# Graph attention on one Trainium2 core: listed rows gathered ahead of direct rows, direct scores summed later, fewer idle products

### Which function is being tuned?

```python
h = maximum(layernorm(x), 0)
s = where(sum(adj, 1) > 0, adj @ h[:, 0], 0)
x = x + relu(h @ w_self.T + s[:, None] * sum(w_neigh, 1))
h = maximum(layernorm(x), 0)
Wh = (h @ W).reshape(n, 4, 64)
e = leaky_relu(sl[:, :, None] + sr.T[None], 0.2)        # sl, sr: Wh times a_l, a_r per head
alpha = softmax(where(adj + eye > 0, e, -inf))
x = x + elu(einsum('nhm,mhd->nhd', alpha, Wh))
```

### What was edited?

The gathers of a pair's lists are issued ahead of its two direct gathers and signal a semaphore of their own, `listed_in`, for which `place` waits. `score_direct` waits for the direct gathers itself and stands behind `score_extra` in VectorE's order; the scatter's wait on `score_step` is adapted to this. TensorE runs 28 unread products before the first pair.

```diff
@@ tensor/gpsimd/vector attention stage
-        self_in, rows_in, pair_out = ([sem(f"{n}{i}") for i in range(RING2)] for n in ("self_in", "rows_in", "pair_out"))
+        self_in, rows_in, listed_in, pair_out = (
+            [sem(f"{n}{i}") for i in range(RING2)] for n in ("self_in", "rows_in", "listed_in", "pair_out"))
...
-            def ask(r, n, dst):
+            def ask(r, n, dst, landed):
...
-                    bounds_check=N - 1, oob_is_err=False).then_inc(rows_in[r], 16)
+                    bounds_check=N - 1, oob_is_err=False).then_inc(landed, 16)
...
+                for n, m in enumerate(range(QUAD_LISTS)[new_lists(r)]):
+                    ask(r, 2 * DIRECT + n, E_of(k, r)[:, m, :], listed_in[r])
                 for a in range(2):
-                    ask(r, a, G[r][:, a, 1, :])
-                for n, m in enumerate(range(QUAD_LISTS)[new_lists(r)]):
-                    ask(r, 2 * DIRECT + n, E_of(k, r)[:, m, :])
+                    ask(r, a, G[r][:, a, 1, :], rows_in[r])
...
-                    pe.wait_ge(score_step, (t - 1) * SCORE + 2)
+                    pe.wait_ge(score_step, (t - 1) * SCORE + 1)
...
-            for _ in range(40):
+            for _ in range(28):
                 nc.tensor.matmul(p_pack[:], pack_w[:, 0, :], pack_w[:, 0:4, :], start=True, stop=True)
...
-                dve.wait_ge(rows_in[r], (k + 1) * (2 * DIRECT + n) * 16)
+                dve.wait_ge(listed_in[r], (k + 1) * n * 16)
...
             def score_direct(k, r):
+                dve.wait_ge(rows_in[r], (k + 1) * 2 * DIRECT * 16)
                 nc.vector.tensor_tensor(sc[r][:, :, :, 0:ROWS], G[r][:, :, :, SR:SR + HEADS].rearrange("p a j h -> p a h j"),
                                         slp[:, two(k, r), :, 0:ROWS], ALU.add).then_inc(score_step, 1)
...
-            run_pairs(dve, (place, 0), (sum_exps, 1), (score_direct, 0), (invert, 1), (add_x, 3), (weights, 1), (weigh_direct, 1),
-                (take_low, 3), (score_extra, 0), (select, 1), (leaky, 0), (collapse, 1),
+            run_pairs(dve, (place, 0), (sum_exps, 1), (invert, 1), (add_x, 3), (weights, 1), (weigh_direct, 1),
+                (take_low, 3), (score_extra, 0), (score_direct, 0), (select, 1), (leaky, 0), (collapse, 1),
                 (weigh_extra, 1), (highest, 0), (shift, 0))
```

More of the change, by code:

```diff
@@ L1149, in place @@
                                         each_slot(E_of(k, r)[:, new, SR:SR + HEADS], EXTRA, n), ALU.mult).then_inc(placed, 1)
-            def score_direct(k, r):
-                nc.vector.tensor_tensor(sc[r][:, :, :, 0:ROWS], G[r][:, :, :, SR:SR + HEADS].rearrange("p a j h -> p a h j"),
-                                        slp[:, two(k, r), :, 0:ROWS], ALU.add).then_inc(score_step, 1)
             def score_extra(k, r):
@@ L1158, in score_extra, with score_direct @@
                                         ).then_inc(score_step, 1)
+            def score_direct(k, r):
+                dve.wait_ge(rows_in[r], (k + 1) * 2 * DIRECT * 16)
+                nc.vector.tensor_tensor(sc[r][:, :, :, 0:ROWS], G[r][:, :, :, SR:SR + HEADS].rearrange("p a j h -> p a h j"),
+                                        slp[:, two(k, r), :, 0:ROWS], ALU.add).then_inc(score_step, 1)
             def leaky(k, r):
```

### What did one profiled run look like?

One profiled execution on the slowest core, in us unless ns is written; L12 is line 12 of the kernel. 1 busy time (PEld: TensorE's weight loads), 2 busy tenths in 40 slices (PEclk: granted clock), 3 DMA queues, 4 the chain that ended last, 5 costly groups with the idle time before them and its releaser, 6 DMA issues.

```text
span 946.3 us, 14424 instructions
## 1 busy us (share of the span) xinstructions
PE 744.3 (79%) x3611; PEld 480.0 (51%) x3612; DVE 704.3 (74%) x2942; ACT 355.0 (38%) x1289; POOL 346.9 (37%) x417
## 2 busy tenths in 40 slices
PE   1276887778677877787887878787797899999997
PEld 1034555544455554454555445454465476666664
DVE  6766777767766777677676777777676589989897
ACT  1022344333433344334333443344335244444442
POOL 1013323232322223223322233223322777777770
PEclk9979899989998989999789998999898799999999
DMA  9999999999999999999999999999931456666662
GB/s 297 410 422 419 419 422 421 423 420 423 423 424 420 421 421 418 418 415 407 413 410 418 406 412 407 418 414 407 413 152 33 125 172 179 185 183 185 176 185 74
DMA packets 67700, 321.99 MB, mean 340 GB/s; under 512 B 12984, under 2 KB 46867, under 8 KB 51232
## 3 DMA queue, kind: packets, MB, share of 16 engines
q1 hardware_dynamic: 44160, 293.88, 76.2%
q0 software_dynamic: 13056, 17.43, 7.6%
q10 hardware_dynamic: 10400, 9.74, 3.1%
HBM read 306.09 MB, written 17.07 MB: 341 GB/s over the span
## 4 chain that ended last, share of the span: by engine, by line
DMA 62%; PE 16%; issue 7%; DVE 6%; POOL 5%; SPq 2%; ACT 1%; POOLq 0%; ACTq 0%; DVEq 0%
DMA big<-in_adj_dram 59%; PE p_pack L733 10%; POOL big L1007 5%; DMA big<-row_table,lists 2%; SPq L269 2%; PE p_u L1070 2%; DMA x_rows<-in_x_dram 1%; PE p_u L1063 1%; PE p_row L1070 1%; PE p_hT L1035 1%; DVE big L1211 1%; PE p_gT L1051 1%; DVE big L1228 1%; DVE big L1221 0%; PE p_row L718 0%
## 5 line engine op out<-in xcount | busy, mean ns | idle before, releaser
L733 PE MATMUL p_pack<-big,pack_w 128*128 128x512 fp8e5 x1024 | 290.4, 432 | 140.8 <-DMA big<-in_adj_dram 127.3
L322 POOL DMA_INDIRECT h0g<-h_table,nbr x192 | 191.5, 997 | 474.7 <-ACT nbr L565 398.8
L733 PEld LDWEIGHTS p_pack<-big,pack_w 128*128 128x128 fp8e5 x1024 | 99.8, 103 | 279.3 <-issue 192.1
L1007 POOL DMA_INDIRECT big<-row_table,lists x144 | 145.4, 1010 | 59.2 <-issue 41.9
L393 DVE MAX8 tops<-p_pack 128x8 f32<-128x256 f32 x128 | 48.9, 424 | 129.7 <-PE p_pack L733 129.4
L533 ACT ACTIVATE nbr<-keys 128x1 uint32<-128x1 f32 x64 | 13.0, 203 | 350.9 <-DVE keys L428 350.9
L692 PE MATMUL p_u<-wselfT,big 128*128 128x256 f32 x256 | 71.0, 402 | 0.0
L718 PE MATMUL p_row<-w_gat_and_heads,big 128*128 128x264 f32 x256 | 67.7, 387 | 0.6 <-ACT rows L609 0.6
L665 PEld LDWEIGHTS p_u<-beyond,mapT_all 128*128 128x128 f32 x256 | 49.5, 243 | 18.6 <-issue 8.3
L397 DVE FIND_INDEX8 found<-tops,p_pack 128x8 uint32<-128x256 f32 x128 | 52.6, 424 | 0.0
L692 PEld LDWEIGHTS p_u<-wselfT,big 128*128 128x128 f32 x256 | 49.1, 214 | 4.5
(11 more groups left out here) (170 smaller groups left out, 1428.9 us busy)
## 6 DMA issues: line engine op xcount, KB each, us to landing
big<-in_adj_dram SPq DMA_DIRECT2D x128, 2048.0 KB, 18.3
row_table<-rows ACTq DMA_DIRECT2D x64, 132.0 KB, 9.7
big<-row_table SPq DMA_DIRECT2D x32, 264.0 KB, 3.0
x_rows<-in_x_dram SPq DMA_DIRECT2D x8, 1024.0 KB, 12.8
out_dram<-big SPq DMA_DIRECT2D x24, 256.0 KB, 2.8
h0g<-h_table,nbr POOLq DMA_INDIRECT x192, 6.3
big<-row_table,lists POOLq DMA_INDIRECT x144, 3.2
out_dram<-wselfT SPq DMA_DIRECT2D x8, 256.0 KB, 3.2
```

The lines of the kernel that those rows point to most:

```text
L322: nc.gpsimd.indirect_dma_start(out=h0g[r][:, j:j + 1], out_offset=None, in_=h0_dram[:, :], in_offset=bass.IndirectOffsetOnAxis(ap=nbr[r][: ...
L733: last = nc.tensor.matmul(p_pack[:], pack_w[:, block_no, :], low_bytes(n % HALVES)[:, i, :], start=(block_no == 0), stop=(block_no == BLOC ...
L1007: nc.gpsimd.indirect_dma_start(out=dst, out_offset=None, in_=row_dram[:, :], in_offset=bass.IndirectOffsetOnAxis(ap=lists[r][:, n:n + 1], ...
```

### What were the times without the change?

| | us |
|---|---|
| median of 3 runs | 948.83 |
| lowest and highest | 948.21, 951.04 |
| the profiled execution's own time | 948.23 |
| span of that execution in the trace | 946.3 |
| busy: PE, DVE, ACT, POOL | 744.3, 704.3, 355.0, 346.9 |
| chain that ended last: DMA `big<-in_adj_dram` | 59% of the span |

### Faster or slower?

Run time stayed within half a per cent, down by 0.28%.

The changed kernel takes 945.99 us (median of 20 runs), the kernel before 948.02 us in 20 runs beside it. One of the changed kernel's 20 runs took 1122.29 us at a mean granted clock of 0.57 and stays out of the ratio. The ratio is 0.9972, with a 95% interval of 0.9962 to 0.9981: 0.28% or about 2.7 us faster. The two medians alone differ by 2.0 us, a ratio of 0.9979, which lies in the same interval.

A forecast was written before the change was run, and what follows sets the result against it. The prediction took GpSimd's gathers to bound the attention stage, 1.30 us each and 5.86 us a pair. Placing the last pair 2.6 us earlier gave 948.8 - 2.6 = 946.2 us, range 944.3 to 948.8.

The forecast's parts named there:

- The cause: Attention stage: `place` waits only for its pair's listed gathers, two slots or 2.6 us earlier, while GpSimd's gathers set the pace.
- The forecast number: Whole kernel: 948.8 us before, less 2.6 us for the earlier last placing, gives 946.2 us.
- the forecast's likeliest case: Whole kernel: time within 0.3% of the kernel before, chance 0.47, against 0.45 for faster and 0.08 for slower.
- Where the gain is made: End of the attention stage: the last pair's placing moves from 927.53 to about 924.9 us, and everything behind it follows.
- VectorE's work stays the same: Attention stage, VectorE: the change leaves its work as it was; it needs about as much as TensorE's 5.7 us a pair.
- 0.13 us a pair to make up the 2.6 us: Attention stage: shorter TensorE and VectorE periods leave 0.13 us a pair, about 4 us over 31 pairs, just enough.
- The term of 2.6 us: Last pair: its last listed gather starts at 921.5 us, so placing and all behind it come 2.6 us earlier.
- the gathers' number and cost stay: GpSimd in the attention stage: 144 gathers, 1.30 us each with the gap, unchanged in number, cost and start.
- The wait for direct rows: VectorE's direct sum: rows land 2.6 us behind the listed ones, sum comes about 3.5 us behind `place`, so mostly met.
- The products: TensorE before the first pair: twelve dropped products are 2.6 of 8.81 us; the gap to the first scatter stays, counted nothing.
- The fear that TensorE would be left at its low clock: First pairs: product group at 3.65 instead of 1.96 us, stage never catches up, about 951 us; slower overall had chance 0.08.

### Why the prediction came true, and which steps of it did not

**The cause: right.** The kernel is faster by 0.28% (945.99 against 948.02 us) because VectorE places the listed rows' scores without waiting for two further gathers. The gathers set the pace of the attention stage before, 1.30 us each and 5.86 us a pair, and everything at the end hangs on the last pair's placing. When the changed kernel was made to gather direct rows first and wait for all of them again, it took 1.0015 of the time before instead of 0.9972 (the 95% intervals are 0.9998 to 1.0032 and 0.9962 to 0.9981), and its stage, from the first gather to the last store, 209.71 instead of 205.46 us.

**The forecast number: near, with some luck.** It was 948.8 - 2.6 = 946.2 us, and 945.99 us was measured. The kernel before stood at 948.02 us in the 20 runs, 0.8 us lower than the three runs from which the forecast started, and the medians differ by 2.0 us and not by 2.6 us. The two misses cancel. The gain of 0.28% lies in the forecast's likeliest case, within 0.3%, but its interval of 0.19 to 0.38% covers that border.

**Where the gain is made: only in part as forecast.** The forecast took it at the end, from the last pair's order, with VectorE catching up on the gathers pair by pair. The order at the end is needed: with the new order in the first 16 pairs alone the early start was lost where the order turned, and the ratio was 1.0012. But it isn't enough: with the new order in the last 16 pairs alone the ratio was 0.9989 (0.9978 to 1.0000), and the stage of 207.95 us was no shorter than the 207.60 us before. Along VectorE, the changed kernel makes its first placing 2.48 us earlier behind the first gather, takes 0.25 us longer from there to the last placing and 0.09 us longer behind it: 2.14 us in all. So the gain is an early start that is kept, and not a gap that is closed.

**The step "VectorE's work stays the same": wrong.** The sum of the direct scores used to run in the 0.3 us in which the reciprocal waits for the sum of the exponentials, and cost nothing. Behind the sum of the listed scores (`score_extra`) it costs 0.09 us a pair, and VectorE's undelayed period goes from 5.73 to 5.82 us. Waiting for all gathers and only summing late gave a stage of 209.71 us against 207.60 us before, in one trace of each. Half of VectorE's final subtraction taken out of that kernel brought the period to 5.67 us and the ratio from 1.0015 to 0.9988, a part of which comes from the shorter end. So the longer period is a cost; its size isn't fixed.

**The step "0.13 us a pair to make up the 2.6 us": missed with it.** Only 5.86 - 5.82 = 0.04 us a pair is left, 1.2 us over 31 pairs. This didn't matter as much as it might, because VectorE started 2.48 us earlier and had only to keep its lead.

**The term of 2.6 us: too large at the end of the trace.** Between the last gather's start and the last placing the stage became shorter by 1.75 us (3.41 to 1.66 us). The last listed rows landed at 921.9 us and VectorE, still in the pair ahead, placed them at 922.80 us. Another 0.48 us came from the gathers, which the forecast had left as they were, and 0.09 us were lost behind the last placing.

**The step "the gathers' number and cost stay": right, but not their pauses.** The first gather of each pair waits for TensorE's mixing four pairs earlier, which frees its buffers. The forecast counted no wait there. In the kernel before, this mixing ended at 881.70 us, and the 114th of the 144 gathers, the first of the 26th pair, paused 1.07 us beyond the usual gap:

```profile
879.71 1.99 PE L1070 MATMUL p_u<-big 128*128 128x256 f32 x8
...
884.98 1.00 POOL L1007 DMA_INDIRECT big<-row_table,lists  x1 [1.38 <-issue]
```

In the changed kernel the mixing ended 4.5 us ahead of that gather, and there was no pause:

```profile
875.21 1.99 PE L1071 MATMUL p_u<-big 128*128 128x256 f32 x8
...
881.70 1.00 POOL L1008 DMA_INDIRECT big<-row_table,lists  x1 [0.30 <-issue]
```

All six traces without the whole change have this pause, of 0.9 to 1.7 us, and in all six the gather starts 3.23 to 3.27 us behind the end of that mixing. The two traces with the whole change have it 4.5 us and more behind, and no pause. This gather also waits for ScalarE to write its lists, but in all six that was done about 1.1 us ahead of the mixing. So the traces point to the mixing: the earlier placing brings it forward, and the pause goes. The 1.07 us is more than the 0.48 us by which the gathers as a whole became shorter; in the changed kernel's trace small delays at other gathers, none over 0.13 us, took back the rest.

**The wait for direct rows: right.** Forecast was that it would mostly be met; it cost 2.0 us in three waits among the first pairs. With the sum left at its old place it cost 11.4 us, and the ratio was 0.9987: the earlier placing needs the later sum, and each part alone gives less than both.

**The products: right.** With 40 products instead of 28 in the changed kernel the ratio was 0.9969 and the stage 205.14 us. They end ahead of the first scatter either way. The fear that TensorE would be left at its low clock didn't come true: over the first pairs the granted clock was 0.95 in the changed kernel (744 to 752 us) and 0.51, nearly the lower level of 1.2 GHz, before (749 to 757 us), and the first group that mixes direct rows took 1.98 us, not 3.65 us. With 40 products that group took 3.31 us, and the kernel was just as fast, so the clock in the first pairs didn't decide the time.

**What stays open.** At five other pair starts, in three of the kernels with some pair waiting for all gathers, a gather held by the mixing started 0.86 to 0.87 us behind it; at the 114th it takes 3.2 us. Why this one needs 2.4 us more isn't known, and no run changed the mixing alone.

### What carries over to other kernels?

Where one engine's gathers set the pace, order them by when their data are needed, give each group a semaphore of its own, and put work between the landings: here two gathers of 1.30 us each were taken off the wait, but only with the second consumer moved 3.7 us behind the first. Before moving a small operation, look at what it stands between: if it fills the time in which the next one waits for a result, it costs nothing there and its full issue time elsewhere (0.09 us a pair here). Compare the pacing engine's period with the next one's: with 5.86 against 5.82 us, a lead that is lost is hardly won back. And look at what the pacing engine itself waits for: here a late consumer held it through the buffers that it had to free.

### What did the runs show of the hardware?

A gather's record on GpSimd ends after 1.00 us, but its data landed 2.7 to 4.9 us after its start in the changed kernel (the trace tells the landing of 56 of the 144 gathers). The Trainium skill, "Perfetto Trace Analysis", section "Summary: the profiler window per engine type", says that the reported window of a DMA issued from GpSimd ends when its descriptors are generated and that the data movement is hidden from it. This trace agrees on the second part, with a median landing of 3.2 us; where the descriptors end it doesn't show:

```profile
L1008 POOL DMA_INDIRECT big<-row_table,lists x144: 997/1002/2364, 732.5 to 921.1; - x144
...
DMA to landing us min/median/max: 2.7/3.2/4.9
```

One gather, the second, took 2.36 us in the changed kernel, 2.38 us before and 2.37 us in the six other traces. It stood beside VectorE's longest operation of the stage each time:

```profile
732.78 2.53 DVE L1132 TENSOR_TENSOR big<-big,sl_all 128x2304 f32<-128x2304 f32 x1
732.92 1.28 ACT L1099 ACT_TABLE_LOAD   x1
733.82 2.36 POOL L1008 DMA_INDIRECT big<-row_table,lists  x1 [0.31 <-issue]
735.35 0.96 DVE L1136 TENSOR_TENSOR big<-big,sl_all 128x768 f32<-128x768 f32 x1
```

The gather ended at 736.18 us, 0.87 us behind the end of that operation. Gathers beside VectorE's 1.22 us products kept their 1.00 us, and so did the first gather, which ran beside the long operation for 0.7 us. ScalarE's table load ran at the same time too. So it isn't shown that VectorE's operation holds the gather; none of the runs separates these.
